# Cross-attention steps with keys projected per head pair, scores and values in 64-row products, and GpSimd in the low parts

**Profiler page.** How to read it: one execution, slowest core, us unless ns; L and a number is a source line. 1 busy time by engine, 2 the same in 40 slices (tenths; PEclk the granted TensorE clock), 3 DMA queues, 4 the chain that set the end, 5 groups by cost and what they waited for, 6 DMA issues and landing times.

```text
span 490.8 us, 7871 instructions; the slowest of 8 cores (488.3 to 490.8 us)
## 1 busy us (share of the span) xinstructions
PE 481.7 (98%) x2800; PEld 396.1 (81%) x2800; DVE 373.7 (76%) x645; ACT 317.8 (65%) x461; POOL 145.3 (30%) x207
## 2 busy tenths in 40 slices
PE   8899999999999999999999999999999999999997
PEld 8799999976777877787877877777878787787776
DVE  3699788778977878787877787787878787778354
ACT  3578788745675666656666666676666656666663
POOL 4249988555303030303020123112010101011011
PEclk9899999999999999999999999999999999999999
DMA  7930004200000000000000000000000000000000
GB/s 189 216 62 3 1 1 103 65 3 1 0 1 1 0 1 0 2 0 2 0 1 0 1 0 2 1 1 0 1 0 0 3 0 1 0 1 0 1 1 23
DMA packets 10066, 8.47 MB, mean 17 GB/s; under 512 B 5868, under 2 KB 9068, under 8 KB 10028
## 3 DMA queue, kind: packets, MB, share of 16 engines
q1 hardware_dynamic: 9596, 7.83, 7.5%
q10 hardware_dynamic: 432, 0.14, 0.1%
HBM read 7.71 MB, written 0.26 MB: 16 GB/s over the span
## 4 chain that ended last, share of the span: by engine, by line
PE 91%; DVE 3%; issue 3%; ACT 1%; DMA 1%; POOL 0%; POOLq 0%; DVEq 0%; ACTq 0%
PE psS L392 10%; PE psO L500 10%; PE psO L507 10%; PE psO L502 10%; PE psB L465 5%; PE psB L463 5%; PE psB L462 5%; PE psA L465 5%; PE psA L463 5%; PE psA L462 5%; PE psA L426 3%; PE psB L531 3%; PE psM L531 3%; PE psM L367 1%; PE psM L371 1%
## 5 line engine op out<-in xcount | busy, mean ns | idle before, releaser
L974 DVE TENSOR_REDUCE mx<-psS 128x1 f32<-128x402 f32 x256 | 137.5, 568 | 46.0 <-PE psS L392 45.6
L1016 DVE TENSOR_TENSOR PL<-Pf,PH 128x1024 fp32r<-128x1024 f32 (+1 forms) x123 | 148.6, 1208 | 19.8 <-ACT PH L835 18.2
L1419 POOL TENSOR_TENSOR xacc<-osum,xacc 128x256 f32<-128x256 f32 x30 | 30.0, 1001 | 278.2 <-ACT osum L821 160.6
L833 ACT ACTIVATE Pf<-psB 128x1024 f32<-128x1024 f32 (+1 forms) x56 | 54.0, 964 | 54.6 <-PE psB L465 54.3
L833 ACT ACTIVATE Pf<-psA 128x1024 f32<-128x1024 f32 (+1 forms) x56 | 54.0, 965 | 52.0 <-PE psA L465 51.8
L500 PE MATMUL psO<-PH,cvH 128*97 128x512 f32 (+1 forms) x208 | 85.8, 413 | 0.5 <-ACT osb L842 0.5
L502 PE MATMUL psO<-PH,cvL 128*96 128x512 f32 (+1 forms) x208 | 81.9, 394 | 0.0
L392 PE MATMUL psS<-cTH,qH 96*128 96x402 f32 x256 | 74.6, 352 | 1.3 <-issue 1.0
L507 PE MATMUL psO<-PL,cvH 128*97 128x512 f32 (+1 forms) x208 | 66.4, 394 | 0.0
L392 PEld LDWEIGHTS psS<-cTH,qH 96*128 96x128 f32 x256 | 47.9, 189 | 16.1 <-issue 2.1
L835 ACT ACTIVATE PH<-psA 128x1024 fp32r<-128x1024 f32 (+1 forms) x56 | 53.6, 957 | 0.0
(11 more groups left out here) (181 smaller groups left out, 859.2 us busy)
## 6 DMA issues: line engine op xcount, KB each, us to landing
cT_in<-in_ctxT SPq DMA_DIRECT2D x2, 600.4 KB
c_in<-in_ctxN SPq DMA_DIRECT2D x2, 576.0 KB
wvo<-in_wo SPq DMA_DIRECT2D x1, 512.0 KB, 11.1
raw_b<-in_wqT SPq DMA_DIRECT2D x2, 256.0 KB, 9.9
raw_a<-in_wo SPq DMA_DIRECT2D x2, 256.0 KB, 5.8
wqk<-in_wp SPq DMA_DIRECT2D x1, 512.0 KB, 3.6
wqk<-in_wq SPq DMA_DIRECT2D x1, 384.0 KB, 5.5
wqk<-in_wk SPq DMA_DIRECT2D x1, 384.0 KB, 6.3
```

Of the source, the lines that this page charges most:

```text
L833: nc.scalar.activation(Pf[b][0:rows, 0:w], src, ACT.Exp).then_inc(f.exp_done, 1)
L974: nc.vector.tensor_reduce(mx[:, f.chunks[c][0], i:i + 1], psS[:, c % 2 * BANK:c % 2 * BANK + SW], AX.X, ALU.max).then_inc(f.s_used, 1)
L1016: nc.vector.tensor_tensor(PL[b][0:rows, 0:w], Pf[b][0:rows, 0:w], f32(PH[b][0:rows, 0:w]), ALU.subtract).then_inc(f.pl_rdy, 1)
L1419: nc.gpsimd.tensor_tensor(xacc[par][:, :, :], osum[hh][:, :, :], xacc[par][:, :, :], ALU.add).then_inc(f.add_done, 1)
```

**Old kernel.**

| | us |
|---|---|
| median of 3 runs | 492.09 |
| the profiled execution | 492.65 |
| its span (slowest core) | 490.8 |
| TensorE (PE) busy | 481.7 (98%) |
| VectorE (DVE) busy | 373.7 (76%) |
| ScalarE (ACT) busy | 317.8 (65%) |
| GpSimd (POOL) busy | 145.3 (30%) |
| start of the query projection in two cross steps that follow each other, PE | 134.02 and 156.89 |
| last DMA-bound slice of the start | 24 to 28, DMA share 1.11 |
| first weight product (psS<-raw_b) on PE | 30.4 |

**Reference program.**

```python
def _attn(x, ctx, Wq, Wk, Wv, Wo, bo):
    q = (x @ Wq).reshape(b, n, HEADS, DHEAD)
    k = (ctx @ Wk).reshape(b, m, HEADS, DHEAD)
    v = (ctx @ Wv).reshape(b, m, HEADS, DHEAD)
    sim = jnp.einsum('bihd,bjhd->bhij', q, k) * scale
    attn = jax.nn.softmax(sim, axis=-1)
    return jnp.einsum('bhij,bjhd->bihd', attn, v).reshape(b, n, INNER) @ Wo + bo
...
h = _ln(x, g1, be1)
x = _attn(h, h, Wq1, Wk1, Wv1, Wo1, bo1) + x
h = _ln(x, g2, be2)
x = _attn(h, context, Wq2, Wk2, Wv2, Wo2, bo2) + x
h = _ln(x, g3, be3)
y = h @ Wp + bp
a, gate = (y[..., :FF_HID], y[..., FF_HID:])
x = a * jax.nn.gelu(gate, approximate=False) @ W2 + b2 + x
```

**Modification.** In the cross steps the keys of a pair are projected in the kernel (five products over 64 rows for each head: two for the first 64 context columns' high and low weights, one for their low context, two for the other 32 columns), head 0 on rows 0 to 63 and head 1 on rows 64 to 127. Context keys lie in two halves, in two parts per step, and the projected keys get a high and a low copy (K2H by ScalarE, K2L by VectorE). Scores are four products for each head over 64 rows (three of queries and keys, one that subtracts the maximum), 256 columns each. Key projections and scores share the two PSUM buffers psA and psB in a fixed ring. Each value product is split into rows 0 to 63 (into psO) and the rest (into psM), and VectorE adds the two at the end of a step; the products of a group are issued after the scores of the group two later, with three buffers for the exponentials. GpSimd takes the low parts of groups 1, 3 and 5. A maximum is now of two heads at once: 8 products of 2 x 402 keys, over both halves of psS. Key tiles have 124 keys. The raw weights are loaded in copies and transposed in the self steps; three parts of the first pair's keys are projected there too. The lines below follow the file: set-up, TensorE, ScalarE, VectorE, GpSimd. Lines taken out are not shown.

```diff
...
+    KP = (M + KT - 1) // KT
+    KP += KP % 2
+    LAST = M - (KT - 1) * KP
+    assert P - 32 < LAST <= KP and P - 32 < KP <= P
+    HALF = (M + 1) // 2
+    HALF += HALF % 2
+    JW = (HALF + 1) // 2
+    JW += JW % 2
...
+                   [(t, k0) for k0 in (0, HALF, HALF - SW, M - SW) for t in range(NT)])
+        assert len(f2.groups[-1]) == 1 and SC == 4 and SW == JW
+        maxima_at = {"S0": 0, "S1": 1, "K1": 2, "S2": 3, "S3": 4, "V1": 5, "V2": 6, "S5": 7}
+        assert sorted(maxima_at.values()) == list(range(f2.C)) and f2.G == 7
+        POOLED, OWN = (1, 3, 5), (0, 2, 4, 6)
...
+        def ring_scores(step, g):
+            ring_of["scores", step, g] = len(ring)
+            ring.append((f2.exp_done, 2 * (f2.G * step + g + 1)))
+        def ring_keys(step, j):
+            if step < NS:
+                ring_of["keys", step, j] = len(ring)
+                ring.append((f2.k_lo, key_count(step, j)))
+        ring_keys(1, 0)
+        for step in range(NS):
+            ring_scores(step, 0)
+            ring_scores(step, 1)
+            ring_keys(step + 1, 1)
+            for g in range(2, f2.G):
+                ring_scores(step, g)
+            ring_keys(step + 2, 0)
...
+            for hh, r in enumerate(own):
+                for o, c in copies:
+                    sp.dma_start(raw_b[1][r, :, o:o + c.stop - c.start],
+                                 wkT2[:, hh * H // 2:(hh + 1) * H // 2, c]).then_inc(ld_raw[0], 16)
             load_ctx(0)
...
+                pe.wait_ge(ld_raw[n], 64 if n else 16 * (2 + 2 * len(copies)))
+                if n == 0:
+                    for j in range(WG // 2):
...
+                o, wH, wL = qbank(f, s), wst[0][e][:, 0, :], wst[1][e][:, 0, :]
+                mm(o, wH, kT[0][par][:, :], start=True, stop=False)
+                mm(o, wL, kT[0][par][:, :], start=False, stop=False)
+                mm(o, wH, kT[1][par][:, :], start=False, stop=True).then_inc(f.q_ps, 1)
...
+            def ring_free(n):
+                if n >= 2:
...
+            def project_k(f, s, j):
+                bank, keys = key_bank(s, j), parts(s)[j]
+                n = keys.stop - keys.start
+                pe.wait_ge(f.kprep, 2 * (s // NP) + (j + 1 if s else 2))
+                pe.wait_ge(f.w_rdy, s + 1)
+                if s > 0:
+                    ring_free(ring_of["keys", s, j])
+                wH, wL, wE = (wk[a][s % 2] for a in range(3))
+                terms = [(wH, cA[0]), (wL, cA[0]), (wH, cA[1]), (wE, cE[0]), (wE, cE[1])]
+                for i, (w, c) in enumerate(terms):
+                    for hh, r in enumerate(own):
+                        last = mm(bank[:, hh * BANK:hh * BANK + n], w[r, :], c[r, keys],
+                                  start=(i == 0), stop=(i == len(terms) - 1))
+                last.then_inc(f.k_ps, 1)
...
+            def max_scores(f, s, c):
...
+                        pe.wait_ge(f.ev_rdy, 2 * (s - 2))
+                t, k0 = f.chunks[c]
+                pe.wait_ge(f.k_hi, key_count(s, 0) if s and k0 in (0, HALF) else all_keys(s))
+                for hh, r in enumerate(own):
+                    last = mm(psS[:, hh * BANK:hh * BANK + SW], qH[slot(f, s)][r, t * P:(t + 1) * P],
+                              K2H[s % 2][r, k0:k0 + SW], start=True, stop=True)
                 last.then_inc(f.s_ps, 1)
...
+            def score_tiles(f, s, g):
+                e, n = slot(f, s), ring_of["scores", s, g]
+                kH, kL, buf = K2H[s % 2], K2L[s % 2], f.stbuf[n % 2]
+                def product(keys, queries, first=False, last=False):
+                    for i, (k, rows) in enumerate(f.groups[g]):
+                        for hh, r in enumerate(own):
+                            done = mm(buf[0:rows, hh * BANK + i * NQ:hh * BANK + (i + 1) * NQ], keys(r, k, rows),
+                                      queries[r, 0:NQ], start=first and i == 0,
+                                      stop=last and i == len(f.groups[g]) - 1)
+                    return done
+                def keys_of(t):
...
+                ring_free(n)
                 if g == 0:
                     pe.wait_ge(f.q_hi, s + 1)
...
+                if g == 0:
+                    pe.wait_ge(f.k_lo, all_keys(s))
+                product(keys_of(kL), qH[e])
...
+                product(keys_of(kH), qL[e])
+                if g == 0:
+                    pe.wait_ge(f.m_rdy, s + 1)
+                product(lambda r, k, rows: ones[r, 0:rows], mR, last=True).then_inc(f.st_ps, 1)
...
+            def values(f, s, g):
+                gg, par = f.G * s + g, at(s)[3]
...
+                def product(v, w, probs, first=False, last=False):
+                    for i, (k, rows) in enumerate(f.groups[g]):
+                        for bank, r in ((psO, slice(0, LOW)), (psM, slice(LOW, rows))):
+                            done = mm(bank[0:w, :].rearrange("p (h q) -> p h q", h=2), v[r, k, 0:w],
+                                      tile_of(probs, r, i), start=first and g == 0 and i == 0,
+                                      stop=last and g == f.G - 1 and i == n - 1)
+                    return done
+                product(cv[0][par], CT + 1, XH[b], first=True)
+                product(cv[1][par], CT, XH[b])
+                pe.wait_ge(*low_done(gg))
+                product(cv[0][par], CT + 1, XL[b], last=True).then_inc(f.av_done, 1)
...
+            def side_products(f, s):
...
+                if more:
+                    turn_max(f, s + 1)
...
+                if s >= 1:
+                    project_pair(f, s - 1, range(1, 2 * NT), out)
+                if more:
+                    pe.wait_ge(f.m_rdy, s + 2)
+                if s >= 1:
+                    project_pair(f, s - 1, range(1), out).then_inc(f.op_ps, 1)
+                if s + 2 < NS:
+                    project_query(f, s + 2)
...
             def cross_step(f, s):
...
                 more = s + 1 < NS
...
+                def maxima(place):
+                    if more and place in maxima_at:
+                        max_scores(f, s + 1, maxima_at[place])
+                score_tiles(f, s, 0)
+                maxima("S0")
+                if s >= 1:
+                    values(f, s - 1, f.G - 2)
+                score_tiles(f, s, 1)
+                maxima("S1")
+                if s >= 1:
+                    values(f, s - 1, f.G - 1)
                 if more:
...
+                    project_k(f, s + 1, 1)
+                if s in (2, PREPF + 2):
+                    pe.wait_ge(f.s_used, f.C * (s + 1) + maxima_at["K1"])
+                    if s == 2:
+                        prepare(f, 1, tbank)
+                        pe.wait_ge(f.hT_rdy, 2)
+                    else:
+                        ff_transpose(0, tbank)
+                        pe.wait_ge(ff.h_rdy, 1)
+                maxima("K1")
+                for g in range(2, f.G):
+                    score_tiles(f, s, g)
+                    maxima("S%d" % g)
+                    if g == (f.G - 1 if more else 3):
+                        side_products(f, s)
+                    values(f, s, g - 2)
+                    maxima("V%d" % (g - 2))
+                if s + 2 < NS:
+                    project_k(f, s + 2, 0)
...
                 act.wait_ge(f.st_ps, gg + 1)
...
+                if gg < 3:
+                    act.wait_ge(f1.av_done, NS + 3)
+                else:
+                    act.wait_ge(f.av_done, gg - 2)
+                nc.scalar.activation(group_of(XF[b], g), src, ACT.Exp).then_inc(f.exp_done, 1)
+                nc.scalar.activation(group_of(XH[b], g), src, ACT.Exp).then_inc(f.exp_done, 1)
...
             def cross_step(f, s):
...
+                more = s + 1 < NS
+                exps(f, s, 0)
+                exps(f, s, 1)
+                if s >= 1:
+                    o_out(f, s - 1)
+                if more:
+                    key_high(f, s + 1, 1)
+                if s == 2:
+                    prepare(f, 1, 1, tbank)
+                    prepare_high(f, 1, 1)
+                if s == PREPF + 2:
+                    ff_turned(0)
+                for g in range(2, f.G):
+                    exps(f, s, g)
+                    if not more and g == 3:
+                        cross_divided(f, s - 1)
+                if more and s >= 1:
...
+            def chunk_max(f, s, c):
                 dve.wait_ge(f.s_ps, f.C * s + c + 1)
...
+                nc.vector.tensor_reduce(mx[:, :, :].rearrange("p (h t) c -> p h t c", h=2)[:, :, c % NT, c // NT],
+                                        halves(psS)[:, :, 0:SW], AX.X, ALU.max).then_inc(f.s_used, 1)
...
+            def cross_low(f, s, g):
                 gg = f.G * s + g
...
+            def join_values(f, s):
+                dve.wait_ge(f.o_sb, s + 1)
+                w = f.DV + 1
+                nc.vector.tensor_tensor(osb[0:w, :], psM[0:w, :], osb[0:w, :], ALU.add).then_inc(f.o_sum, 1)
...
             def cross_step(f, s):
...
+                maxima(0, 1)
```

(173 more changed lines are left out.)

616 lines of the change are left out of this document (309 added, 307 removed).

**Estimate beforehand.** TensorE was taken to bound the cross steps (22.9 us each); 2.9 us less work, less some 0.2 for row-size changes and 1 to 1.5 of stops, nets 1.3 us a step, 20 us in all: 472 us, range 455 to 490.

**After the run.** New time over old: 1.063, so slower.

The changed kernel takes 523.61 us against 492.01 us: 1.063 times as long, interval 1.0585 to 1.0676. The forecast was 472 us, between 455 and 490. One of four executions was in a slower state for either kernel (539.3 and 538.4 us): the two medians are of all four, the ratio is of the other three, which were 521.7 to 524.5 us and 491.8 to 492.1 us.

A forecast was written before the change was run, and what follows sets the result against it.

The forecast's parts named there:

- TensorE's own work: Cross steps: TensorE's sum falls by 2.9 us, less some 0.2 for changes between row sizes, to 20.2 us a step.
- The stops: Cross steps: two chains across the step's end were expected to stop TensorE for 1 to 1.5 us a step.
- two chains over the end of the step: Last reduction to maximum rows, before query projection; exponentials 5 and 6 through division to key copies, before the second scores.
- The totals of the other engines: Per cross step: VectorE about 16.5 us; ScalarE 12.3 plus about 4; GpSimd three times 2.4 plus some 4.
- the single buffer: Cross steps: the one buffer of maxima, named with the key-score ring as putting the three-engine chain in series.
- more while GpSimd runs: Cross steps: VectorE's about 16.5 us a step was expected to grow while GpSimd runs; no size given.
- The self steps: Steps before the cross steps: with more weight work and longer loads, expected to roughly break even.
- the 1.3 forecast: Cross steps: net gain of 1.3 us a step, 20 us in all.
- The way to end slower that I had named: Chain in series, 3.5 us more a step than TensorE's work; weight copies delay start 8 us: about 508 us; slower, 0.10.
- the ring: Cross steps: buffers that keys share with scores; with the single maxima buffer, 3.5 us more a step than TensorE's work.

**Why the prediction was wrong.**

The main cause of the loss: VectorE's eight reductions of 2 x 402 maxima a step, 0.99 us each, with TensorE now waiting for them and for what stands behind them. They are no more work than before (127.1 us of VectorE against 137.5), but TensorE's products of maxima waited for them 0.3 us in the whole span before and 9.7 after. With them cut to 16 keys, and nothing else, the kernel took 493.7 us in place of 523.6, against 492.0 before the change. With GpSimd's low parts and the joining of the value halves cut short too, it took 480.9 us, with TensorE's products as many and as long. Of the 51.6 us between forecast and measurement, about 19 are the regular step (22.8 us where 21.6 was forecast, sixteen times), 14 a few odd steps, 12 the time ahead of the cross steps and 3 the end.

- **TensorE's own work: right.** The forecast was 20.2 us for a cross step; by the starts of its products it is about 20.3, an estimate: 19.9, and 0.4 where one kind of product follows another. 64-row products of the two heads do run side by side. The Trainium skill, "TensorEngine Tiling (Array Packing)", section "Key Properties", says that a change of the tiling mode drains the engine. No run here shows the cost of that by itself: the first value pair behind a 128-row product was followed after 0.32 us and not 0.23, but in the kernel before the first value product behind the output products, without a change to 64 rows, was followed after 0.32 us as well.
- **The stops: mis-sized, and this step made the sign wrong.** I put 1 to 1.5 us a step, which gives a step of 21.6; 22.8 was measured, that is about 2.5 us of stops (22.8 less 20.3, an estimate), so the regular step gained nothing (22.9 to 22.8 us). I had named two chains over the end of the step. A third was missing: the first value products wait for VectorE to join the halves, behind two reductions and a low part, 0.5 us a step.
- **The totals of the other engines were right, their order was not.** For VectorE I summed 16.5 us a step and 16.7 were measured, for ScalarE about 16.3 and 16.0 (its exponentials are 13.5 and not 12.3, as I left out the last, narrow group, and the rest is less). No stop follows from a total.
- **It is VectorE's queue more than the single buffer.** Short reductions brought the step to 21.5 us. Reductions of full length that read a constant, so that TensorE need not wait for the buffer, left it at 22.4: 0.4 us of 1.3 is the buffer, the rest I put down to time in the queue, which no run showed by itself. VectorE was busy for 70% of the span; the mean hid it.
- **VectorE beside GpSimd: mis-sized.** I wrote "more while GpSimd runs". The low part of 512 columns at the step's end took 2.13 us with GpSimd's low part beside it, and 0.69 with GpSimd's cut to 8 columns; that alone took the step to 22.3 and the kernel to 510.9 us, although its slowest core lost some 4 us at a lower clock.
- **Two steps were not in the sum at all.** Cross steps 2 and 12 take 29.4 and 27.8 us, 11.6 more than two regular ones. TensorE turns normed rows there in the bank of the maxima and waits 1.5 us for ScalarE to empty it; without the transposes these steps took 24.8 us each on a core whose clock stayed at full speed. Then VectorE's low part of those rows takes 2.6 us beside GpSimd's low part, and 0.42 without, and holds TensorE for 1.7 us. The granted clock was 0.88 and 0.94 in the two steps, which by an estimate is some 5 of their 57 us. With the transposes in place and the reductions cut short, each took 23.2 us, 1.7 over a regular step of that run, at full clock: that is the transposes' own wait. Another 2.8 us went in steps 9 to 11, where for a part GpSimd's split of feed-forward weights stands ahead of its low parts; with short low parts these steps took 22.5 to 22.8 us.
- **The self steps did not break even:** the first cross mark is 11.9 us later. A part is GpSimd, which waits 9.2 us for the context's load and holds up the next query weights; with the splitting two steps later the kernel took 519.5 us, where the changed kernel took 521.7 at the least. The rest lies mostly in the three steps that project the first pair's keys (7.8, 8.7 and 6.7 us between their marks, where 5.7 to 6.0 was usual), and 3.0 us more go in the stretch from the last self mark to the first cross mark; no run took these apart.
- **Even the best case was little.** With all three pieces short the step is 21.1 us, as TensorE still stops for about 0.8 us a step; the trace names ScalarE's exponentials for a part of it. That is a gain of 1.8 us a step against the 1.3 forecast, but the self steps keep 10 us of it: 0.977 of the time before.
- **The way to end slower that I had named was near, at a chance of 0.10.** It put the single buffer and the ring at 3.5 us a step over TensorE's work and the start at 8 us. By its own terms that is about 513 us and not the 508 I wrote. Measured were 2.5 us of stops, 11.9 ahead of the cross steps, and the odd steps, which it did not have. The single buffer is a part of it, 0.4 us a step; no run took the ring's part out.

**What to carry to other kernels.**

Where one engine is busy all the time and a change gives it less to do, the gain is set by the order of the other engines' queues: for each of its waits, add up what stands in the releasing engine's queue ahead of the release, even where that engine is only 70% busy. A short operation that another engine waits for (here the joining of the value halves, 0.68 us) stops it for what stands ahead of it too: 0.5 us a step here. And count the odd steps, the few that also prepare the next stage, apart from the regular ones: here two of them cost as much as all of the self steps' loss.

**What the runs showed of the hardware.**

- Two engines kept each other out. VectorE's subtraction of 512 columns from two SBUF operands took 2.13 us while GpSimd's ran, and ended 0.54 us after it; alone 0.69. VectorE's subtraction of 256 columns took 2.62 us beside GpSimd and 0.42 alone. GpSimd's took 3.05 there, and 2.43 where VectorE read from PSUM; VectorE's reductions stayed at 0.99 beside GpSimd. The Trainium skill, "SBUF — State Buffer", section "SBUF: two separate sides", says that the pair of ports which the two share is an exclusive lock, held for a whole instruction, and that VectorE needs it with two SBUF inputs; the trace agrees, in both directions.
- A stop can cost more than itself. In the windows after, PE was busy for 2.84 of 4 us while it waited at the transposes of step 2; in the next two windows its granted clock, 1.00 until then, was 0.82 and 0.76, that is partly at the level of 1.2 GHz and not 2.4. The second stop of the step, with PE busy for 2.81 of 4 us, was followed by 0.60. It need not be so: with the reductions cut short TensorE waited as long at the same transposes, and the granted clock was 1.00 over the whole step.

```profile
176.00:180.00 4.00, 2.84 (x32) 2.26 (x28) 2.13 (x2) 3.29 (x5) 1.17 (x1) 1.00 0.00 0
180.00:184.00 4.00, 3.24 (x27) 2.45 (x29) 3.13 (x4) 2.68 (x4) 3.36 (x7) 0.82 0.02 4
184.00:188.00 4.00, 4.00 (x38) 3.24 (x36) 1.35 (x3) 1.27 (x2) 0.46 (x1) 0.76 0.00 0
188.00:192.00 4.00, 2.81 (x34) 2.17 (x30) 4.00 (x3) 2.61 (x3) 3.07 (x3) 1.00 0.00 0
192.00:196.00 4.00, 3.47 (x26) 3.11 (x28) 2.33 (x3) 1.20 (x2) 0.41 (x1) 0.60 0.01 4
```
